# Attention stage: each batch prepared three steps ahead in place of two, with a count of its own for the q and k stores

## What was changed

A batch is prepared one step earlier (p3, p4, p5, norm of q and k, split and store three steps ahead in place of two; p0, p1, p2 four ahead), and so the prologue holds a fourth round of preparation and a third store. The staged v gets a second buffer. The stores of q and k count on a semaphore of their own (`qk_out`), and the wait for them moves from behind the store to the first stack of the same batch, a step later. The two result stores share one count. All five orders are new.

```diff
-MHA_PE = "NM1- x0 x1 T0- v1- p3 x2 p4 p5 x3 T1- x4 p0 x5 x6 OT- p1 x7 NM0 PR- p2 v0"
-MHA_ACT = "NM1- t12- t13- t14- t15- R v1- p3 t0 t1 p4 p5 t2 t3 t4 t5 t6 t7 t8 p0 OT- p1 NM0 t9 t10 t11 p2 v0"
-MHA_DVE = "R0 s0 T0- s1 s2 R1 s3 s4 s5 s6 T1- s7 s8 s9 s10 PX- s11 N s12 s13 s14 s15 PR-"
-MHA_POOL = "ones split neg_max0 neg_max1"
-MHA_SP = "NM1- q3- load1- store q0 NM0 q1 load0 q2 PR-"
+MHA_PE = "x0 NM1- T0- x1 p3 x2 v1- x3 p4 p5 x4 p0 T1- x5 p1 x6 OT- NM0 x7 PR- p2 v0"
+MHA_ACT = "t12- t13- NM1- R t14- t15- t0 t1 v1- p3 t2 p4 t3 p5 t4 p0 t5 t6 t7 p1 t8 OT- NM0 t9 p2 t10 t11 v0"
+MHA_DVE = "R0 s0 s1 s2 s3 PX- T0- s4 s5 R1 s6 s7 s8 s9 T1- s10 s11 s12 s13 N s14 s15 PR-"
+MHA_POOL = "ones neg_max0 split neg_max1"
+MHA_SP = "NM1- load1- q3- q0 NM0 q1 load0 q2 store PR-"
...
-            VS = sb("v_staged", [P, 2, H, DK])
+            VS = sb("v_staged", [P, 2, 2, H, DK])
...
-            xy_step, x1_out = sem("x1_y_step"), sem("x1_out")
-            y_out = sem("y_out")
+            xy_step, results_out = sem("x1_y_step"), sem("results_out")
+            qk_out = sem("qk_rows_out")
...
-            FIRST, LAST = 2, B - 4
+            FIRST, LAST = 2, B - 6
...
                     return -1 <= i < B - 1
                 if x == "N":
+                    return -5 <= i < B - 5
+                if x in EARLY:
                     return -4 <= i < B - 4
-                if x in EARLY:
-                    return -3 <= i < B - 3
-                return -2 <= i < B - 2
+                return -3 <= i < B - 3
...
-            for i in (-3, -2, -1):
+            for i in (-4, -3, -2, -1):
...
-                def store(s, done):
+                    return 16 * (2 * i + (k + 1))
+
+                def store(s):
                     b, _, n = s
                     sp.wait_ge(split_step, 4 * b + 4)
-                    sp.dma_start(self.k_rows[n][:, 0], KS[:, n, 0].bitcast(F32)).then_inc(rows_out, 16)
-                    sp.dma_start(self.k_rows[n][:, 1:3], KS[:, n].bitcast(F32)).then_inc(rows_out, 16)
-                    sp.dma_start(self.q_rows[n][:, 0:2], QS[:, n].bitcast(F32)).then_inc(rows_out, 16)
-                    sp.dma_start(self.q_rows[n][:, 2], QS[:, n, 0].bitcast(F32)).then_inc(rows_out, 16)
-                    sp.wait_ge(rows_out, done)
+                    sp.dma_start(self.k_rows[n][:, 0], KS[:, n, 0].bitcast(F32)).then_inc(qk_out, 16)
+                    sp.dma_start(self.k_rows[n][:, 1:3], KS[:, n].bitcast(F32)).then_inc(qk_out, 16)
+                    sp.dma_start(self.q_rows[n][:, 0:2], QS[:, n].bitcast(F32)).then_inc(qk_out, 16)
+                    sp.dma_start(self.q_rows[n][:, 2], QS[:, n, 0].bitcast(F32)).then_inc(qk_out, 16)
 
                 def stack(s, quarter):
                     b, j, n = s
                     m, pair = quarter // 2, quarter % 2
+                    if quarter == 0:
+                        sp.wait_ge(qk_out, 64 * b + 64)
...
                     i = s[0]
                     if x == "store" and there(i, "p5"):
-                        store(at(s, 2), stored(i, 2))
-                    elif x in ("q0", "q1", "q2") and there(i, "p5"):
+                        store(at(s, 3))
+                    elif x in ("q0", "q1", "q2") and there(i, "t0") and there(i + 2, "t0"):
...
-                        max_load(at(s, 1), 0, stored(i, 3))
+                        max_load(at(s, 1), 0, stored(i, 2))
...
-                    store(started(0), 64)
+                    store(started(0))
                     for quarter in range(4):
                         stack(started(0), quarter)
-                    store(started(1), 128)
+                    store(started(1))
                     for quarter in range(3):
                         stack(started(1), quarter)
                     item("NM0", started(-1))
-                    max_load(started(0), 0, 144)
+                    store(started(2))
+                    max_load(started(0), 0, 16)
...
-                    freed(pool, at(s, -2), "p5")
-                    freed(pool, at(s, -2), "p4")
+                    freed(pool, at(s, -3), "p5")
+                    freed(pool, at(s, -3), "p4")
...
-                    g.tensor_copy(VP[:, n, :, :, 0:DK], VS[:]).then_inc(vp_ready, 1)
+                    g.tensor_copy(VP[:, n, :, :, 0:DK], VS[:, n]).then_inc(vp_ready, 1)
...
-                        split(at(s, 2))
+                        split(at(s, 3))
...
+                    split(started(2))
...
-                    b = at(s, 3 if x in EARLY else 2)[0]
+                    b, _, n = at(s, 4 if x in EARLY else 3)
...
-                        if known(b, 1):
-                            act.wait_ge(vp_ready, b)
-                        s_.activation(VS[:], w.rearrange("p (c h d) -> p c h d", c=2, h=H), ACT.Copy).then_inc(free[f], 1)
+                        if known(b, 2):
+                            act.wait_ge(vp_ready, b - 1)
+                        s_.activation(VS[:, n], w.rearrange("p (c h d) -> p c h d", c=2, h=H), ACT.Copy).then_inc(free[f], 1)
...
-                        dve.wait_ge(x1_out, 16 * b)
+                        dve.wait_ge(results_out, 32 * b)
+                        dve.wait_ge(stats, 2 * b)
...
-                    if known(b, 1):
-                        dve.wait_ge(y_out, 16 * b)
...
-                        norm(at(s, 4))
+                        norm(at(s, 5))
...
-                    for i in (-3, -2, -1):
+                    for i in (-4, -3, -2, -1):
```

More of the change, by code:

```diff
@@ L1224, in results @@
                     freed(sp, s, "PR-")
-                    sp.dma_start(self.x1_rows[:, sl(2 * b, 2), :], XR[:]).then_inc(x1_out, 16)
+                    sp.dma_start(self.x1_rows[:, sl(2 * b, 2), :], XR[:]).then_inc(results_out, 16)
                     sp.wait_ge(xy_step, 3 * b + 3)
-                    sp.dma_start(self.out_rows[:, sl(2 * b, 2), :], YB[:]).then_inc(y_out, 16)
+                    sp.dma_start(self.out_rows[:, sl(2 * b, 2), :], YB[:]).then_inc(results_out, 16)
                 def item(x, s):
@@ L1262, in tail @@
                     results(s)
-                    sp.wait_ge(y_out, 16 * B)
-                    sp.wait_ge(x1_out, 16 * B)
+                    sp.wait_ge(results_out, 32 * B)
                 steps(sp.Fori, prologue, step, tail)
@@ L1308, in ones @@
                     b, _, n = s
-                    freed(pool, at(s, -2), "p3")
+                    freed(pool, at(s, -3), "p3")
                     if known(b, 2):
@@ L1379, in roots @@
                 def roots(s):
-                    b = at(s, 2)[0]
+                    b = at(s, 3)[0]
                     act.wait_ge(ms_step, 2 * b + 2)
@@ L1460, in norm @@
                     if known(b, 1):
-                        filled(dve, at(s, -4), "p0")
+                        filled(dve, at(s, -5), "p0")
                     for t in range(2):
@@ L1556, in prologue @@
                 def prologue():
-                    item("N", started(-4))
-                    for i in (-3, -2, -1):
+                    item("N", started(-5))
+                    for i in (-4, -3, -2, -1):
                         for x in ("R0", "R1", "N"):
@@ L1597, in prep @@
                     x = f"p{k}"
-                    b = at(s, 3 if x in EARLY else 2)[0]
+                    b = at(s, 4 if x in EARLY else 3)[0]
                     if k == 0:
```

## The program it belongs to

```python
h = _rms(x, n1_w)
heads = lambda w_: (h @ w_.T).reshape(B, T, HEADS, HD).transpose(0, 2, 1, 3)
q = _rms(heads(wq), qn_w)
k = _rms(heads(wk), kn_w)
v = heads(wv)
scores = jnp.einsum('bhqd,bhkd->bhqk', q, k) * HD ** (-0.5)
causal = jnp.tril(jnp.ones((T, T), bool))
scores = jnp.where(causal[None, None], scores, -jnp.inf)
attn = jax.nn.softmax(scores, axis=-1)
ao = jnp.einsum('bhqk,bhkd->bhqd', attn, v).transpose(0, 2, 1, 3).reshape(B, T, C) @ wo.T
ao = ao.at[:, :, :M].set(0.0)
x = x + ao
```

## Where the time went without the edit

| | before |
|---|---|
| three runs, median (lowest to highest) | 4019.48 us (4006.78 to 4019.5) |
| profiled execution: time, span | 4007.01 us, 4005.2 us |
| granted TensorE clock, mean of the span | 0.952 |
| TensorE busy, of the span | 3564.2 us (89%) |
| VectorE, ScalarE, GpSimd busy | 59%, 47%, 17% |
| stage 1838 to 2760 us: TensorE busy of 922 us | 793.81 us |
| the same: VectorE, ScalarE busy | 555.23 us, 450.45 us |
| the same: mean share of the DMA engines | 0.40 |

### One profiled run, no edit

One profiled execution on the slowest core, in us unless ns is written; L12 is line 12 of the kernel. 1 busy time (PEld: TensorE's weight loads), 2 busy tenths in 40 slices (PEclk: granted clock), 3 DMA queues, 4 the chain that ended last, 5 costly groups with the idle time before them and its releaser, 6 DMA issues. The chain is left out here.

```text
span 4005.2 us, 76037 instructions
## 1 busy us (share of the span) xinstructions
PE 3564.2 (89%) x22996; PEld 2607.4 (65%) x23018; DVE 2360.3 (59%) x5431; ACT 1897.1 (47%) x3548; POOL 678.2 (17%) x1849
## 2 busy tenths in 40 slices
PE   4999997566589999996888989887999999999999
PEld 3666663344456666663555666565888888888888
DVE  5777775899757777774566666665333333333333
ACT  2666664788635555653455555553322222222222
POOL 2434341000022332322222222221000000000000
PEclk8999998788889999997999999998999999999999
DMA  4333331000022222222344344443101001001000
GB/s 155 107 102 106 103 105 52 1 0 0 12 82 88 90 91 87 91 76 74 122 136 149 132 134 145 145 132 104 32 17 32 16 16 31 16 16 31 16 16 16
DMA packets 238835, 287.88 MB, mean 72 GB/s; under 512 B 29456, under 2 KB 202512, under 8 KB 238736
## 3 DMA queue, kind: packets, MB, share of 16 engines
q1 hardware_dynamic: 238736, 286.62, 22.1%
HBM read 157.54 MB, written 128.98 MB: 72 GB/s over the span
## 5 line engine op out<-in xcount | busy, mean ns | idle before, releaser
L761 DVE TENSOR_REDUCE a_neg_max<-psum 128x2 f32<-128x512 f32 x512 | 328.1, 686 | 114.0 <-PE psum L909 110.0
L1496 DVE TENSOR_REDUCE d_neg_max<-psum 128x3 f32<-128x384 f32 x512 | 267.2, 552 | 191.6 <-PE psum L1637 191.1
L761 DVE TENSOR_REDUCE c_neg_max<-psum 128x2 f32<-128x512 f32 x512 | 333.0, 685 | 67.3 <-PE psum L909 66.3
L660 ACT ACTIVATE c_exps<-psum 128x512 f32<-128x512 f32 x512 | 282.2, 596 | 100.2 <-PE psum L927 100.0
L2585 PE MATMUL psum<-e_hidden_l,e_e_l_high 128*128 128x512 f32 x1024 | 321.0, 395 | 0.8 <-POOL e_e_l_low L2347 0.8
L1394 ACT ACTIVATE d_exps<-psum 128x384 f32<-128x384 f32 x512 | 221.8, 484 | 201.6 <-PE psum L1656 200.9
L660 ACT ACTIVATE a_exps<-psum 128x512 f32<-128x512 f32 x512 | 278.3, 594 | 6.2 <-PE psum L927 6.2
L2526 DVE SCALAR_TENSOR_TENSOR e_y<-psum,wts,e_y 128x192 f32<-128x192 f32 x256 | 107.0, 418 | 246.5 <-PE psum L2604 246.5
L2585 PEld LDWEIGHTS psum<-e_hidden_l,e_e_l_high 128*128 128x128 f32 x1024 | 192.8, 188 | 46.2 <-POOL e_e_l_low L2347 1.2
L2491 DVE CAST e_hidden_l<-e_hidden_f 128x512 fp32r<-128x512 f32 x160 | 70.9, 443 | 236.4 <-ACT e_hidden_f L2389 236.4
L2585 PE MATMUL psum<-e_hidden_l,e_e_l_low 128*128 128x512 f32 x512 | 201.9, 394 | 0.0
(11 more groups left out here) (377 smaller groups left out, 8659.2 us busy)
## 6 DMA issues: line engine op xcount, KB each, us to landing
a_q_stacked<-q_high_low SPq DMA_DIRECT2D x256, 96.0 KB, 2.2
c_q_stacked<-q_high_low SPq DMA_DIRECT2D x256, 96.0 KB, 2.2
d_q_stacked<-q_high_low SPq DMA_DIRECT2D x256, 96.0 KB, 2.3
d_k_stacked<-k_high_low SPq DMA_DIRECT2D x256, 96.0 KB, 2.3
q_high_low<-a_q_high_low SPq DMA_DIRECT2D x32, 512.0 KB, 2.7
q_high_low<-c_q_high_low SPq DMA_DIRECT2D x32, 512.0 KB, 2.7
k_high_low<-d_k_high_low SPq DMA_DIRECT2D x32, 512.0 KB, 3.0
q_high_low<-d_q_high_low SPq DMA_DIRECT2D x32, 512.0 KB, 3.8
```

Of the source, the lines that this page charges most:

```text
L660: s_.activation(EX[:, exp_slot(t)], st_bank[bank(n, t)], ACT.Exp).then_inc(exp_done, 1)
L761: v.tensor_reduce(NM[:, m, :, e, h], sc_bank[bank(n, u)].rearrange("p (t k) -> p t k", t=2), AX.X, ALU.max, negate=True).then_inc(sc_used, 1)
L1496: v.tensor_reduce(NM[:, m, :, e, h], sc_bank[bank(n, u)][:, 0:384].rearrange("p (g k) -> p g k", g=3), AX.X, ALU.max, negate=True).then_in ...
```

## Measured

About level: a run takes 0.41% more time than it did.

The changed kernel takes 4029.68 us (median of 8 runs, 4027.02 to 4033.12), the kernel before 4012.32 us in the same comparison. The ratio is 1.0041, with a 95% interval of 1.003 to 1.0052: slower by 17 us, or 0.4%. The profiled execution took 4028.94 us (span 4026.8 us, granted clock 0.941, before 0.952).

What follows compares the result with a forecast made beforehand. TensorE was taken to bound the steady stretch, busy 688 of 770 us. Gains of 57 us and 8 of clock, less 9 and 6, gave 50 us less: 3965 us, 8 times in 10 between 3925 and 4012 us.

Steps and rivals of the forecast that it cites:

- the three waits: TensorE's steady-stretch waits for stacked keys (29 us, nearly vanishing), row maxima (33, winning 20), copied transpose (13, winning 11): 57 us back.
- new small waits: On TensorE, chiefly p4 waiting for the norm of q and k: about 0.3 us a step, 9 us lost.
- The way to the other side: 1.5 MB store ending a step delays row maxima and stacks; x4 or x6 stands 3 us, 29 steps: about 4045 us.
- The clock: TensorE's granted clock, at 0.97 of its higher level in the steady stretch: fewer gaps may give back 8 us.
- The ceiling: Steady stretch: at most the 82 us of TensorE idle time plus some clock can be won; the work stays the same.
- The prologue: Fourth preparation round ahead of the steps: takes 13 us, some 7 us of TensorE work saved in the last steps, 6 lost.

## Review

### Why the prediction was wrong

The forecast was 50 us faster, to 3965 us, with a range of 3925 to 4012 us; measured was 17 us slower, 4029.7 us against 4012.3.

**The main cause.** In its new place `PX-`, the refill of the x1 buffer, stands ahead of `T0-` on VectorE and waits for the result stores, which the change queues behind the 1.5 MB store of q and k. TensorE's values matmuls `v1-` wait for `T0-`, which has to read their PSUM bank empty first. That is a new wait of 87.6 us, against 77 us that the change saved on the three waits it was aimed at. With `PX-` alone put back to its old place late in VectorE's step (behind s10) this wait was zero and the kernel took 3990.8 us in place of 4029.7. Of the 21.6 us between the two profiled executions, 16.4 are the longer prologue and 5.2 the stretch from the first to the last score tile, where the saving had been expected.

**The three waits were read rightly.** The forecast said that TensorE's waits for stacked keys, row maxima and the copied transpose would give back 57 us. From the first to the last score tile they fell from 90.8 to 13.6 us. The stand at `v1-` could have hidden them, but it did not: with `PX-` back in its old place and the last stack of q and k issued ahead of the load of the row maxima (both repairs, below), nothing stands at `v1-`, and they were 8.9 us.

**The step that failed** was "against it go new small waits", put at 9 us, chiefly for p4, the transposes of the normed q and k, which wait for VectorE's norm. The new waits were 97 us, nearly all of them at `v1-`, which the sum did not have. The 9 us were too few as well: p4 waited only 3.2 us in the changed kernel, where the stand at `v1-` comes ahead of it, but 22.9 us in 26 waits with both repairs.

The forecast looked at which group follows which on TensorE, but not at what VectorE has to finish before it frees a bank, and not at the new semaphore on which `PX-` waits. Both stand in the diff: `PX-` moves from behind s10 to ahead of `T0-`, and its wait changes from x1 to both results. What only the traces could tell is how late the results land: 3.4 to 3.8 us after issue, 2.4 to 2.5 us before. Issued ahead of the store they took 2.4 and 2.5 us again, the wait fell to 1.1 us, and the kernel took 4001.2 us. Counted apart again but behind the store, the wait was still 67.6 us and the kernel took 4009.9 us. So the wait needs the place behind the store, and the shared count adds some 20 us to it. The place costs in two ways: in the step that was read, SyncE spends 2.3 us on issuing the store before it comes to the results, and then they land 0.9 to 1.4 us later than before; which of the two weighs more wasn't tried. The page "DMA: Bandwidth & Descriptors" of the Trainium skill, section "Queues, rings and completion order", says that on each DMA engine descriptors are consumed in ring order; with that the trace agrees: results issued behind 1.5 MB of the same queue land 0.9 to 1.4 us later. It doesn't tell this order from DMA engines that are simply full (a mean share of 1.01 between 2324.5 and 2328).

**The way to the other side was half right.** The forecast named the store at the end of the step as the risk, by way of late row maxima and stacks (the transfers that bring q and k back stacked on partitions), with x4 or x6 standing about 3 us a step. The store was the culprit, but by way of the results. The other chain is real, but hidden: it shows only once `v1-` no longer waits, as 50.5 us of `x4`, the fifth group of score tiles, standing mostly 1.2 to 1.5 us a step for the stack that SyncE issues behind the load of the row maxima. With that stack put ahead of the load and `PX-` back in its old place, the kernel took 3902.7 us, 2.7% less than the kernel before; with the stack moved alone it took 4023.8 us.

**The clock was mis-sized, and had the wrong sign.** The forecast gave 8 us back for fewer gaps. In the changed kernel the granted clock of the score stretch fell from 0.95 to 0.91; on 738 us of TensorE work that is some 31 us, an estimate from the two clocks. Most of the long stands of TensorE were followed by the lower level: 0.50 for 2.7 us in one step, in which `v1-` took 2.79 us and not 1.51. Behind 26 of the 27 stands it took longer than 1.51 us, behind one, of 3.10 us, it did not. What sets the one apart isn't shown. The Trainium skill, page "TensorE: Matmul & The Clock Gate", section "HAM oscillation — how this bites in real kernels", describes a kernel whose every burst of matmuls starts cold after a wait for a DMA. This trace agrees in part: 0.50 behind the stand of 2.9 us, but 1.00 behind the one of 3.10 us.

**The ceiling was too low.** The forecast said that at most the 82 idle microseconds of the 770 and some clock could be won, since the work itself stays the same. With both repairs the stretch from first to last score took 722.9 us in place of 844.2: 61 us less idle time, and 60 us less busy time for the same matmuls, at a clock of 0.98 in place of 0.95. The clocks give an estimate of the parts: 745.3 us of busy time at 0.95 are 722.5 at 0.98, so some 23 us are clock. The other 37 us came with the new order: between the changed kernel and the repaired one busy time falls only as the clock rises (738.0 us at 0.91 are 685.3 at 0.98; 685.4 was measured). Why the same matmuls keep TensorE busy for less time in the new order, tighter overlap perhaps, isn't shown. In the changed kernel this gain is there too, and the lower clock takes most of it.

**The prologue** was put at 13 us, less 7 saved at the end. It took 16.4 us more. Interleaving the fourth round with the first scores gave 7 us, hardly clear of the runs' spread, and left the `v1-` wait as it was, 87.2 us, so the prologue is a part of the loss and not the whole.

### What to carry to other kernels

When an in-order engine's list is rearranged, look up, for every item that moves up, what it waits for, and then who needs the items that now stand behind it; a buffer refill ahead of a bank release ties the bank to a DMA. A store that may land late should not stand in the queue ahead of small transfers that someone waits for soon. One wait can hide another: here each of two edits alone gave 39 and 6 us and both gave 127, so a first repair that brings back less than its wait is a reason to read the waits again.

### What the runs showed of the hardware that was not expected

Waits of mostly 1.2 to 1.5 us once a step, in the kernel with `PX-` moved back alone, went with a clock of 0.93 in the score stretch, and with one more edit, which took these waits away, it was 0.98. Taking away 46 us of idle time (83.8 to 37.5 us) there shortened the stretch by 85.5 us (808.4 to 722.9 us). The other 39 us are busy time, and the two clocks give nearly as much (724.6 us at 0.93 are 687.7 at 0.98, an estimate). So here an idle microsecond of TensorE went with 0.85 us of slower matmuls.
